# Cross-attention on eight cores: score rows two units ahead, and the maxima of two units turned by one matmul

**Trace summary.** How to read it: one execution, slowest core, us unless ns; L and a number is a source line. 1 busy time by engine, 2 the same in 40 slices (tenths; PEclk the granted TensorE clock), 3 DMA queues, 4 the chain that set the end, 5 groups by cost and what they waited for, 6 DMA issues and landing times.

```text
span 477.9 us, 10892 instructions; the slowest of 8 cores (475.6 to 477.9 us)
## 1 busy us (share of the span) xinstructions
PE 461.4 (97%) x4606; PEld 417.9 (87%) x4606; DVE 354.0 (74%) x405; ACT 207.6 (43%) x396; POOL 81.3 (17%) x59
## 2 busy tenths in 40 slices
PE   1999999999999999999999999999999999999995
PEld 1898989989898998989899898989999898989973
DVE  2545797767876876787787678767877787777975
ACT  3544543465433344365534433355544334334433
POOL 5303000053200000033400000024500000020073
PEclk9999999999999999999999999999999999999999
DMA  7977534448265641549344551738525662543601
GB/s 206 300 194 193 114 83 98 104 84 215 50 141 120 163 99 42 115 92 227 73 101 99 172 125 29 146 75 191 136 63 119 190 146 50 106 90 73 145 1 40
DMA packets 20480, 57.47 MB, mean 120 GB/s; under 512 B 9352, under 2 KB 9480, under 8 KB 20176
## 3 DMA queue, kind: packets, MB, share of 16 engines
q1 hardware_dynamic: 20432, 56.78, 51.4%
HBM read 18.28 MB, written 0.46 MB: 39 GB/s over the span
## 4 chain that ended last, share of the span: by engine, by line
PE 94%; DVE 2%; DMA 2%; ACT 1%; issue 0%; SPq 0%; DVEq 0%; ACTq 0%
PE ps_keys L436 16%; PE ps_rows L414 10%; PE ps_o L457 8%; PE ps_v L394 6%; PE ps_k L370 6%; PE ps_v L396 6%; PE ps_v L395 6%; PE ps_k L371 6%; PE ps_k L372 6%; PE ps_k L394 3%; PE ps_k L395 3%; PE ps_k L396 3%; PE ps_v L370 3%; PE ps_v L372 3%; PE ps_v L371 3%; DMA raw_sb<-ctxT 2%
## 5 line engine op out<-in xcount | busy, mean ns | idle before, releaser
L907 DVE TENSOR_REDUCE p_sum_sb<-p_ring_sb 125x112 f32<-125x1344 f32 x60 | 154.9, 2582 | 58.1 <-ACT p_ring_sb L730 56.8
L895 DVE TENSOR_REDUCE ps_rows<-ps_rows 112x1 f32<-112x1500 f32 x64 | 110.3, 1724 | 11.6 <-PE ps_rows L414 11.6
L730 ACT ACTIVATE p_ring_sb<-ps_keys 125x448 f32<-125x448 f32 x191 | 97.2, 543 | 36.2 <-PE ps_keys L436 34.5
L436 PEld LDWEIGHTS ps_keys<-qt_sb,kk_sb 99*125 99x125 f32 x764 | 97.6, 188 | 6.7 <-issue 1.2
L436 PE MATMUL ps_keys<-qt_sb,kk_sb 99*125 99x112 f32 x764 | 100.4, 267 | 0.1
L394 PE MATMUL ps_v<-wv_hi_sb,c_hi_sb 128*125 128x256 f32 x248 | 70.7, 285 | 0.0
L396 PE MATMUL ps_v<-wv_hi_sb,c_lo_sb 128*125 128x256 f32 x248 | 69.8, 281 | 0.0
L395 PE MATMUL ps_v<-wv_lo_sb,c_hi_sb 128*125 128x256 f32 x248 | 69.6, 281 | 0.0
L1080 POOL TENSOR_TENSOR qt_sb<-q_sb,const_sb 96x448 fp32r<-96x448 f32 x16 | 14.9, 930 | 293.2 <-PE ps_keys L436 276.8
L414 PE MATMUL ps_rows<-kk_sb,qt_sb 97*112 97x500 f32 x192 | 56.8, 404 | 0.0
L1068 POOL TENSOR_TENSOR c_lo_sb<-raw_sb,c_hi_sb 128x1000 fp32r<-128x1000 f32 x19 | 40.9, 2152 | 59.6 <-ACT c_hi_sb L689 59.6
(11 more groups left out here) (111 smaller groups left out, 659.1 us busy)
## 6 DMA issues: line engine op xcount, KB each, us to landing
kk_sb<-k_hi_sb SPq DMA_DIRECT2D x128, 187.5 KB, 3.3
kk_sb<-k_lo_sb SPq DMA_DIRECT2D x64, 187.5 KB, 3.1
raw_sb<-ctxT SPq DMA_DIRECT2D x21, 500.0 KB, 6.7
v_sb_sb<-ctxT SPq DMA_DIRECT2D x3, 500.0 KB, 10.4
p_ring_sb<-wvT SPq DMA_DIRECT2D x2, 512.0 KB, 13.5
p_ring_sb<-wqT SPq DMA_DIRECT2D x1, 1024.0 KB, 14.4
wo_out_sb<-woT SPq DMA_DIRECT2D x1, 1024.0 KB, 7.1
q_sb<-q_nat_sb SPq DMA_DIRECT2D x36, 28.0 KB, 1.9
```

Source lines behind the costliest of these rows:

```text
L436: mm = nc.tensor.matmul(key_bank(n)[0:SC, c * PW:(c + 1) * PW], kk[0:KR + 3, j, at:at + SC], q, start=True, stop=True)
L730: nc.scalar.activation(p_ring[0:SC, u % NPR, i * SH:(i + 1) * SH], key_bank(n)[0:SC, 0:SH * PW].rearrange("p (c n) -> p c n", c=SH), ACT.E ...
L895: nc.vector.tensor_reduce(m, ps_rows[0:PW, :, 0:SQ], AX.XY, ALU.max).then_inc(raw_max_ready, 1)
L907: nc.vector.tensor_reduce(p_sum[0:SC, t % 2, j], p_ring[0:SC, u % NPR].rearrange("p c n -> p n c"), AX.X, ALU.add).then_inc(sum_ready, 1)
```

**Old kernel.**

| what | value |
|---|---|
| device time, median of 3 runs | 480.62 us (480.25 to 482.54) |
| profiled execution, device time | 479.97 us |
| its span (slowest core) | 477.9 us; all cores 475.6 to 477.9 us |
| busy: PE, PEld, DVE, ACT, POOL | 97%, 87%, 74%, 43%, 17% |
| granted TensorE clock | 0.997 to 0.999 of full speed |
| chain that ended last | PE 94%, DVE 2%, DMA 2%, ACT 1% |
| maximum of a unit's rows (VectorE reduction) | 64 times, mean 1724 ns |
| sum over a unit's chunks (VectorE reduction) | 60 times, mean 2582 ns |
| copies of keys into kk, issue to landing | median 3.1 to 3.3 us |

**Reference program.**

```python
# x: (32, 56, 512), ctx: (32, 1500, 512), mask: (32, 1500); NH = 32 heads of HD = 16
Q = (x @ Wq.T + bq).reshape(B, L, NH, HD)
K = (ctx @ Wk.T + bk).reshape(B, Vn, NH, HD)
Vv = (ctx @ Wv.T + bv).reshape(B, Vn, NH, HD)
scores = jnp.einsum('blhd,bvhd->bhlv', Q, K) / np.sqrt(HD)
scores = jnp.where(mask, scores, -jnp.inf)
attn = jax.nn.softmax(scores, axis=-1)
ctx_ = jnp.einsum('bhlv,bvhd->blhd', attn, Vv).reshape(B, L, H)
y = x + ctx_ @ Wo.T + bo
out = (y - mean(y)) / sqrt(var(y) + 1e-5) * ln_g + ln_b
```

**Patch.**

`m3` becomes one tile of 35 columns, with an even unit's three columns at 0 and an odd unit's at 32, and one matmul turns both; the maxima then lie on PSUM partitions 0 to 2 and 32 to 34. It runs before each even unit, waits for the maxima of two units, and ScalarE reads both out one after the other. Rows are scored two units ahead in place of one, so those of the next step's first unit (u + 4) are scored in the third unit of a step. An odd unit's rows wait for the even unit's maximum alone and no longer for its copy. The third key projection is made in one piece, ScalarE evicts its high part before the exponentials of the second unit, and VectorE makes its low part before the row maximum that used to stand ahead of it. The last steps follow the same order.

```diff
-        m3 = sb("m3", [P, 2, 3], F32R)
+        m3 = sb("m3", [P, 35], F32R)
...
-                if u:
+                if u % 2:
+                    pe.wait_ge(max_ready, u)
+                elif u:
                     pe.wait_ge(max_row_ready, u)
...
             def turn_max(u):
-                pe.wait_ge(max_ready, u + 1)
-                nc.tensor.matmul(ps_rows[0:3, 0, 0:PW], m3[0:PW, u % 2], ident_r[0:PW],
+
+                pe.wait_ge(max_ready, u + 2)
+                nc.tensor.matmul(ps_rows[0:35, 0, 0:PW], m3[0:PW], ident_r[0:PW],
                                  start=True, stop=True).then_inc(max_turned, 1)
...
-            for t in range(2, LAST):
+            for t in range(2, T):
                 u = (t - 1) * NJ
                 turn_max(u)
                 project_k(t, 0, range(0, 2))
                 score_keys(u, 0)
                 score_keys(u, 1)
-                score_rows(u + 1)
+                score_rows(u + 2)
                 project_k(t, 0, range(2, 4))
                 project_k(t, 1)
                 score_keys(u, 2)
-                turn_max(u + 1)
-                project_k(t, 2, range(0, 2))
+                project_k(t, 2)
                 score_keys(u + 1, 0)
                 score_keys(u + 1, 1)
-                score_rows(u + 2)
-                project_k(t, 2, range(2, 4))
+                score_rows(u + 3)
                 times_v(t - 2)
                 denominators(t - 2)
                 score_keys(u + 1, 2)
+                steps = (0, 2, 8, 10, 16) if t == LAST else (0, 2, 12, 14, 24)
                 turn_max(u + 2)
-                project_v(t, 0, 2)
+                project_v(t, steps[0], steps[1])
                 score_keys(u + 2, 0)
                 score_keys(u + 2, 1)
-                score_rows(u + 3)
-                project_v(t, 2, 12)
+                score_rows(u + 4)
+                project_v(t, steps[1], steps[2])
                 score_keys(u + 2, 2)
-                turn_max(u + 3)
-                project_v(t, 12, 14)
+                project_v(t, steps[2], steps[3])
                 score_keys(u + 3, 0)
                 score_keys(u + 3, 1)
-                score_rows(u + 4)
-                project_v(t, 14, 24)
+                score_rows(u + 5)
+                project_v(t, steps[3], steps[4])
                 score_keys(u + 3, 2)
...
             def evict_max(u):
                 t, j = divmod(u, NJ)
-                act.wait_ge(max_turned, u + 1)
-                nc.scalar.copy(qt[KR:KR + 3, t % 2, j], ps_rows[0:3, 0, 0:PW].rearrange(
+                act.wait_ge(max_turned, u // 2 + 1)
+                at = 32 * (u % 2)
+                nc.scalar.copy(qt[KR:KR + 3, t % 2, j], ps_rows[at:at + 3, 0, 0:PW].rearrange(
                     "p (h l) -> p h l", h=2)).then_inc(max_row_ready, 1)
...
             for t in range(2, LAST):
...
                 evict_max(u)
+                evict_max(u + 1)
                 exps(u - 1, C)
...
                     split_hi(b + 1, 0)
                 evict_k_hi(t, 1)
-                evict_max(u + 1)
                 exps(u, C)
-                exps(u + 1, AB)
                 if ahead:
                     split_hi(b + 1, 1)
                 evict_k_hi(t, 2)
+                exps(u + 1, AB)
                 if ahead:
                     split_hi(b + 1, 2)
                 evict_max(u + 2)
+                evict_max(u + 3)
                 exps(u + 1, C)
                 exps(u + 2, AB)
                 evict_v(t, 0)
                 if ahead:
                     split_hi(b + 1, 3)
...
             def row_max(u):
                 m = m_raw[0:PW, u % 2:u % 2 + 1]
-                hi = m3[0:PW, u % 2, 1:2]
+                at = 32 * (u % 2)
+                hi, lo = m3[0:PW, at + 1:at + 2], m3[0:PW, at + 2:at + 3]
                 dve.wait_ge(rows_done, u + 1)
                 nc.vector.tensor_reduce(m, ps_rows[0:PW, :, 0:SQ], AX.XY, ALU.max).then_inc(raw_max_ready, 1)
                 dve.wait_ge(raw_max_ready, u + 1)
                 nc.vector.tensor_scalar(hi, m, FLOOR, None, ALU.max).then_inc(max_hi_ready, 1)
                 dve.wait_ge(max_hi_ready, u + 1)
-                nc.vector.scalar_tensor_tensor(out=m3[0:PW, u % 2, 2:3], in0=m, scalar=FLOOR, in1=hi.bitcast(F32),
+                nc.vector.scalar_tensor_tensor(out=lo, in0=m, scalar=FLOOR, in1=hi.bitcast(F32),
                                                op0=ALU.max, op1=ALU.subtract).then_inc(max_ready, 1)
 
...
-            for t in range(2, LAST):
+            row_max(5)
+
+            for t in range(2, T):
                 u = (t - 1) * NJ
                 chunk_sum(u - 1)
-                row_max(u + 1)
+                row_max(u + 2)
                 evict_k_lo(t, 0)
                 evict_k_lo(t, 1)
                 chunk_sum(u)
-                row_max(u + 2)
                 evict_k_lo(t, 2)
-                chunk_sum(u + 1)
                 row_max(u + 3)
                 normalise(t - 2)
+                chunk_sum(u + 1)
+                row_max(u + 4)
                 chunk_sum(u + 2)
-                row_max(u + 4)
+                row_max(u + 5)
```

More of the change, by code:

```diff
@@ L539, in _ @@
             project_k(1, 1)
+            score_rows(1)
+            project_k(1, 2)
             turn_max(0)
-            project_k(1, 2, range(0, 2))
+            project_v(1, 0, 2)
             score_keys(0, 0)
             score_keys(0, 1)
-            score_rows(1)
-            project_k(1, 2, range(2, 4))
-            project_v(1, 0, 3)
+            score_rows(2)
+            project_v(1, 2, 6)
             score_keys(0, 2)
-            turn_max(1)
-            project_v(1, 3, 5)
+            project_v(1, 6, 8)
             score_keys(1, 0)
             score_keys(1, 1)
-            score_rows(2)
-            project_v(1, 5, 10)
+            score_rows(3)
+            project_v(1, 8, 13)
             score_keys(1, 2)
             turn_max(2)
-            project_v(1, 10, 12)
+            project_v(1, 13, 15)
             score_keys(2, 0)
             score_keys(2, 1)
-            score_rows(3)
-            project_v(1, 12, 17)
+            score_rows(4)
+            project_v(1, 15, 18)
             score_keys(2, 2)
-            turn_max(3)
-            project_v(1, 17, 19)
+            project_v(1, 18, 19)
             score_keys(3, 0)
             score_keys(3, 1)
-            score_rows(4)
+            score_rows(5)
             project_v(1, 19, 24)
             score_keys(3, 2)
-            for t in range(2, LAST):
+            for t in range(2, T):
                 u = (t - 1) * NJ
@@ L769, in _ @@
             split_wv_hi(1)
+            for q in range(NQ):
+                evict_k_hi(1, q)
+            evict_max(0)
+            evict_max(1)
             act.wait_ge(wk_lo_ready, 2)
             act.wait_ge(wv_lo_last_ready, 1)
-            evict_k_hi(1, 0)
-            evict_max(0)
-            evict_k_hi(1, 1)
             exps(0, AB)
-            evict_k_hi(1, 2)
-            evict_max(1)
             exps(0, C)
+            evict_v(1, 0)
             exps(1, AB)
-            evict_v(1, 0)
             evict_max(2)
+            evict_max(3)
             exps(1, C)
@@ L786, in _ @@
             evict_v(1, 1)
-            evict_max(3)
             exps(2, C)
@@ L817, in _ @@
                     split_hi(b + 1, 3)
-                evict_max(u + 3)
                 exps(u + 2, C)
@@ L831, in _ @@
             evict_k_hi(LAST, 1)
-            evict_max(u + 1)
             exps(u, C)
+            evict_k_hi(LAST, 2)
             exps(u + 1, AB)
-            evict_k_hi(LAST, 2)
             evict_max(u + 2)
+            evict_max(u + 3)
             exps(u + 1, C)
             exps(u + 2, AB)
-            evict_max(u + 3)
             exps(u + 2, C)
@@ L945, in _ @@
             nc.vector.memset(eps[:, :], EPS)
-            nc.vector.memset(m3[:, :, :].bitcast(F32), 1.0).then_inc(consts_set, 1)
+            nc.vector.memset(m3[:, :].bitcast(F32), 1.0).then_inc(consts_set, 1)
             split_wk_lo(0)
@@ L1028, in _ @@
             u = LAST * NJ
-            row_max(u + 1)
             chunk_sum(u - 1)
             row_max(u + 2)
+            row_max(u + 3)
             normalise(LAST - 1)
-            row_max(u + 3)
             dve.wait_ge(out_done, 1)
```

**Outcome.** Slower: a run takes 7.1% more time than it did.

The changed kernel takes 516.09 us (median of 6 runs), the kernel before 480.84 us on the same chip: 1.0714 times as long, 95% interval 1.0693 to 1.0735, so about 34 us are lost where about 11 were forecast. The profiled execution took 516.58 us.

What follows compares the result with a forecast made beforehand. TensorE, busy 97% of the span, was taken to bound the kernel: 480.6 plus 17.4 us of waits minus 4 us of turns gave 494, lowered to 492 us since landings may shorten; range 482 to 498.

Steps and rivals of the forecast that it cites:

- The wait in the reload steps: TensorE at the next step's first rows, three context-reload steps: third key transfer lands late, about 3.2 us each (9.6 us).
- The early keys: Low part of the keys no longer behind a row maximum: key and mask transfers about 2 us sooner, 221.1 and 247.5.
- the small waits: The other eight steps miss or narrowly meet the rows' earlier deadline: 0.3 us each taken, 2.4 us in all.
- The steps that begin a batch item: Rows in three such steps wait for the mask row, landing about 247.5: about 1.8 us each (5.4 us).
- The gain: TensorE loses 32 of 64 turning matmuls, each at most about 0.13 us: 2 to 4 us saved.
- The rival: Keys arrive in time, landing faster without colliding with context loads; only turns count, 477.5 us; chance of faster 0.12.

**Why the prediction was wrong.**

The direction was right and the size was not: 492 us were forecast, 482 to 498 as the range, and it became 516. The mechanism of the main loss, TensorE waiting for keys at the rows in the reload steps, was foreseen; its size was not, and the slower clock behind the waits and the waits of the start were not in the sum at all.

**The main cause.** Rows scored two units ahead need the next step's first keys one unit sooner (6.3 us), while the copies of these keys are issued only 2 to 3 us sooner. In the three steps that also reload the context these keys stand in the queue behind two context pieces, and TensorE waits 3.7 to 6.0 us for them (4.7 us in the mean of 24 waits on eight cores). Behind each wait its granted clock is at the lower level of 1.2 GHz for about 5 us. Together that is 21.6 of the 32.6 us by which the mean core is longer. With the rows scored from a tile that needs no keys the kernel took 490.2 us; with the rows as in the change but the keys sent ahead of most of the other transfers, 495.9 us. That the wait is at this place, for these copies, is shown by both.

**The wait in the reload steps, forecast at 3.2 us each: mis-sized.** (Its own figures, a landing at 221.1 and rows at 218.0, give 3.1.) The third key copy was issued 13.3 us into the step and the rows were due at 17.1, each within 0.4 us of the forecast. The landing was carried over from the kernel before at 6.0 us, in the belief that it would at most shorten. It took 8.3 us in the profiled step, 8.4 in the mean of the 24 (7.4 to 9.8): the two context pieces were issued at 225.0 to 227.0 and the keys right behind them, from 227.1, where they had been issued from 211.8 to 215.4 and 215.5 before. From the issue of the first context piece to the landing of the third key copy it is 11.2 us before and 11.6 us after in this step, for the same bytes (two pieces of 500 KB, three copies of 187.5 KB); over the 24 it is 10.5 and 11.5. So issuing the copies sooner behind the pieces did not bring them sooner: they were issued 2.7 us sooner and landed 1.0 us later in the mean (21.8 us into the step, where it was 20.8). The early keys alone, in the kernel before, did the same: issued 2.4 us sooner, landed 1.0 us later, which cost nothing there, since the rows came later. The 6.0 us of the forecast were one step of one core; the mean of the 24 was 4.7, and with it the same sum would have given a wait of only about 2 us (an estimate: issued at 14.1, landed at 18.8, rows at 16.7). That the forecast was not further off is luck. The landing hangs on the pieces, which in turn are issued behind twelve query copies that keep the queue for 8 us. With the keys ahead of all but one piece the same copy took 4.2 us.

**The clock: left out altogether.** The sum counted a wait at its own length. A reload step is 7.0 us longer than one that does not wait (34.9 against 27.9), of which 4.7 are the wait and 2.3 the slow products behind it. Filling the waits with 40 useless matmuls each shortened each of the three steps by 2.1 us, with the clock full throughout, and took the kernel from 516.1 to 509.7 us (of the other steps three became shorter, and the one behind the first filled step 1.7 us longer). Short waits do it too, but not always: in step 10 of the slowest core a wait of 0.76 us was followed by the lower clock for 3.4 us, and the step took 2.8 us longer. In steps 2, 6, 10 and 14 the rows waited 0.2 to 0.9 us on all cores, and in 6 of these 32 cases the clock fell for 3.4 us. So the small waits, forecast at 0.3 us each, cost 0.5 to 1.6 us a step there (4.5 us together in the mean of the cores, of which the waits themselves are 1.9, against 2.4 forecast for all eight such steps).

**The steps that begin a batch item, forecast at 1.8 us each: nearly nothing.** They became 0.2 to 0.3 us longer. The mask row, issued last of the copies that the rows need there, was the term: it took 4.6 us to land before (4.3 to 4.7 on all cores) and was carried over, but took 2.6 us in the profiled step after (2.5 to 3.3), and landed at 266.8, some 0.3 us before the rows were due. Here the error went the other way. It was met narrowly: with the waits of the reload steps filled, the mask row of step 4 took 4.2 us and the rows waited 1.0 us for it.

**The start: not seen.** In step 1 VectorE has no slack: a row maximum, a chunk sum and the two small operations are 4.6 us of work in a unit that takes 4.7. Step 2 begins 4.0 us later on the profiled core (4.3 in the mean). From the first rows to step 2 it is 27.6 us in place of 23.8 in the mean, 3.8 more. Of these, 3.0 are waits of TensorE for the maxima, where it waited 0.1 before: on the profiled core 0.2, 0.8 and 1.4 us at the turns of a pair and 0.7 us at rows. Another 0.7 are the rows of one more unit, now scored ahead of step 2; most of that comes back at the end, which is 0.5 us shorter. (The first turn comes at 46.3 us in place of 42.4, but mainly because the rows of unit 1 and the rest of the third key projection now stand ahead of it; it waits 0.2 us.) The rest of the 4.3 lies ahead of the first rows, where the runs differ by themselves. Without any wait for keys the stretch from the first rows to step 2 was as long (27.5 us), so it comes from the turns in pairs and the order around them and not from the keys; which part of the order at the start has which share was not tried.

**The gain, forecast at 2 to 4 us from 32 turns: wrong in size and in sign.** A turn costs 0.06 us and not 0.13, which is 1.9 us in all for 32. (The bound took 0.21 us for a plain 500-column product, where two such starts are 0.23 us apart in the trace, at 258.06 and 258.29; with that it would have been 0.11.) More than that is given back in the same steps, in the third unit: ScalarE now copies two maxima (0.51 us) ahead of the exponential on which the second block of keys waits, and the eight products of keys there take 1.20 us where they took 0.98. Two turns saved and 0.22 us added make 0.1 us more. A step without any wait for keys came out 0.1 to 0.2 us longer than before.

**The early keys** were counted as help, and are harmless: alone they left the kernel at 480.9 us against 480.1.

**The rival** in the prediction, that the keys arrive in time because they land faster and the time is then 477.5 us, is false as the change stands: in the reload steps they landed slower. With the order of the queue changed it is nearly true there (at most 1.1 us of wait), and the kernel is still slower than before by 15.8 us, 11.8 in the mean of the cores: 3.5 at the start, 3.8 in steps 2, 6, 10 and 14, 2.2 in the reload steps, and the rest mostly in steps 13 and 15. On the slowest core a stop of 1.9 us in step 13, with the low clock behind it, adds 5 us; it looks like a late transfer of instructions (below), which no run tested.

The Trainium skill ("DMA: Bandwidth & Descriptors", section "Queues, rings and completion order") says that descriptors start in ring order while completion is not first in, first out. The trace agrees: a copy issued at 230.34 landed at 235.8, ahead of one issued at 228.33 that landed at 236.6; the copy that was overtaken is the third of unit 0, for which the rows waited.

**What to carry to other kernels.**

When work on a saturated engine is moved ahead, the time that counts is that of its youngest input, taken again with the order and the load of the queue as it will be: a landing time read beside other traffic belongs to that traffic. The copies behind two large loads here landed no sooner for being issued 2.4 us sooner, while a small copy with no load beside it did. Take such a time over all cores and steps and not from one. Price a wait of TensorE at its length plus the slow stretch behind it, here half as much again, and a wait below a microsecond at more than itself. And look at the step in which the engine that makes the results has no slack, here the first, before pairing two results: the pair waits for the second one.

**What the runs showed of the hardware.**

- A wait of 0.76 us (323.0 to 323.8) was followed by the lower clock from 324.0 to 327.4. In steps 2, 6, 10 and 14 six of 32 waits were followed by such a stretch of 3.4 us, the shortest of them 0.6 us; others as long as 0.8 and 0.9 us were not. The windows of step 10 of the slowest core: up to the wait, the slow stretch, and the rest of the step.

```profile
320.97:323.70 2.73, 2.01 (x17) 1.74 (x16) 2.29 (x5) 2.12 (x5) 0.00 (x0) 1.00 0.76 165
324.00:327.40 3.40, 3.40 (x15) 3.10 (x15) 2.86 (x4) 0.00 (x0) 0.00 (x0) 0.50 0.30 60
327.50:336.20 8.70, 8.70 (x74) 8.55 (x74) 4.56 (x4) 2.85 (x6) 0.00 (x0) 1.00 0.32 68
```

- The turning matmul of 3 columns costs TensorE 0.06 us, though it shows as 0.22 us in the timeline. With 35 columns it takes no more: 0.35 us from its start to that of the second product behind it (215.02 to 215.37), where it was 0.34.
- Behind two context pieces of 500 KB the third key copy of 187.5 KB took 4.7 us in the mean of 24 when it was issued 5.8 us behind the first piece, and 8.4 us when it was issued 3.1 us behind it.
- In step 13, where 2 MB of late loads share the engines with the keys, TensorE stopped for 0.3 to 1.9 us with no releaser on ten of 32 cores in four of the kernels (the change, and the change with rows that need no keys, with the keys sent first, with the waits filled), and the step grew by up to 5 us with the lower clock. Each stop ended 1.3 to 1.6 us behind the landing of a 16 KB transfer of instructions that shared the DMA engines with these loads, and the five stops of 0.9 us or more have a transfer that began 13.4 us or more into the step, where 20 of the 22 cores without a stop had theirs by 13.2. In the kernel before these transfers fall on other places of step 13 (from 3.3, from 14.3 to 15.3 and from 25.8 us), and no such stop was seen. That the late instructions are the cause is not shown by a run.
